# Row sums and squared deviations of x by ScalarE's accumulation in place of VectorE's statistics

### What does this kernel compute?

```python
def _layernorm(x, axis=-1, eps=1e-05):
    m = jnp.mean(x, axis=axis, keepdims=True)
    v = jnp.var(x, axis=axis, keepdims=True)
    return (x - m) / jnp.sqrt(v + eps)
...
xn = _layernorm(x, axis=-1)
...
logits = (jnp.einsum('tzd,ed->tze', x, phi_w) + phi_b).reshape(t, z, n, p)
D = jax.nn.softmax(logits, axis=3)
C = jax.nn.softmax(logits, axis=2)
X_tilde = jnp.einsum('tznp,tzd->npd', D, x)
```

### Which lines change?

The statistics of the tiles from the third group on leave VectorE. ScalarE copies each tile with a scale of one and adds up the row into `stats` (the copy goes to a place of XT that is written again later), scales four sums by -1/128, and squares each tile with the negated mean as bias, adding up the row into `mv`. The logarithm takes the 1/128 of the variance as its scale. The number of matmuls in the fill in front of the first turned maxima goes from 6 to 14.

```diff
-            MAX_FILL = 6
+            MAX_FILL = 14
...
+                        e.activation(XT[:, k, 1, :], xn(k), ACT.Copy, accum_out=stats[:, k, 0:1]).then_inc(s_bn)
+
+                def minus_mean(i):
+                    g = later_tiles(i)
+                    if g is not None:
+                        e.wait_ge(s_bn, TPB * (g + 1))
+                        e.activation(mv[:, four(g), 0], stats[:, four(g), 0], ACT.Copy, scale=-1.0 / P).then_inc(s_mean)
+
+                def tile_squares(i, j):
+                    g = later_tiles(i)
+                    if g is not None:
+                        k = g * TPB + j
+                        e.wait_ge(s_mean, i + 1)
+                        e.activation(XT[:, k, 1, :], xn(k), ACT.Square, bias=mv[:, k, 0:1],
+                                     accum_out=mv[:, k, 1:2]).then_inc(s_mv)
...
                 for i in range(-3, UNITS // TPB + 3):
+                    tile_squares(i, 2)
+                    tile_squares(i, 3)
                     max_copied(i - 2, 1)
...
                     exp_slots(i - 2, 1, 1)
+                    tile_sum(i + 1, 0)
+                    tile_sum(i + 1, 1)
                     max_copied(i - 2, 2)
...
                     normalised(i - 1, 1)
+                    tile_sum(i + 1, 2)
+                    tile_sum(i + 1, 3)
+                    minus_mean(i + 1)
                     max_copied(i - 2, 3)
                     sum_log(i - 2, 2)
                     deviation_log(i)
...
                     normalised(i - 1, 2)
+                    tile_squares(i + 1, 0)
+                    tile_squares(i + 1, 1)
                     max_copied(i - 1, 0)
...
-                        for k in range(g * TPB, (g + 1) * TPB):
-                            e.bn_stats(stats[:, k, :], xn(k)).then_inc(s_bn)
...
-                            e.bn_aggr(mv[:, k, :], stats[:, k, :]).then_inc(s_mv)
```

More of the change, by code:

```diff
@@ L292, in build @@
             s_nr = sem("p1_normalised")
+            s_mean = sem("p1_minus_mean")
             def unit(i, r):
@@ L616, in scalar1, with tile_sum @@
             def scalar1(e):
+                def tile_sum(i, j):
+                    g = later_tiles(i)
+                    if g is not None:
+                        k = g * TPB + j
+                        if j == 0 and g == FIRST:
+                            e.wait_ge(s_x[1], 16)
+                        if j == 0 and g * TPB % QX == 0:
+                            e.wait_ge(s_x[g * TPB // QX + 1], 16)
+                        e.activation(XT[:, k, 1, :], xn(k), ACT.Copy, accum_out=stats[:, k, 0:1]).then_inc(s_bn)
[5 more added lines that the diff above has]
+                def tile_squares(i, j):
+                    g = later_tiles(i)
+                    if g is not None:
+                        k = g * TPB + j
+                        e.wait_ge(s_mean, i + 1)
+                        e.activation(XT[:, k, 1, :], xn(k), ACT.Square, bias=mv[:, k, 0:1],
+                                     accum_out=mv[:, k, 1:2]).then_inc(s_mv)
                 def deviation_log(i):
@@ L620, in deviation_log @@
                         e.wait_ge(s_mv, TPB * (g + 1))
-                        e.activation(std[:, four(g)], mv[:, four(g), 1], ACT.Ln, bias=EPS[:, 0:1]).then_inc(s_std)
+                        e.activation(std[:, four(g)], mv[:, four(g), 1], ACT.Ln, bias=EPS[:, 0:1],
+                                     scale=1.0 / P).then_inc(s_std)
                 def deviation_inverse(i):
@@ L755, in vector1, with phi_second_sums, phi_second_means, minus_mean_rstd @@
             def vector1(e):
-                def statistics(i):
-                    g = later(i)
-                    if g == GROUPS_X:
+                def phi_second_sums(i):
+                    if later(i) == GROUPS_X:
                         e.wait_ge(s_phi, 48)
                         phi_sums(e, phi_second, HC)
[L761 to L765, removed]
-                        for k in range(g * TPB, (g + 1) * TPB):
-                            e.bn_stats(stats[:, k, :], xn(k)).then_inc(s_bn)
-                def moments(i):
-                    g = later(i)
-                    if g == GROUPS_X:
-                        phi_means(e, HC, 3)
[L773 to L776, removed]
-                            e.bn_aggr(mv[:, k, :], stats[:, k, :]).then_inc(s_mv)
-                def minus_mean(i):
+                def phi_second_means(i):
+                    if later(i) == GROUPS_X:
+                        phi_means(e, HC, 3)
+                def minus_mean_rstd(i):
                     g = later_tiles(i)
@@ L782, in minus_mean @@
                         e.wait_ge(s_rstd, 1 + i + 1)
-                        e.scalar_tensor_tensor(nmr[:, four(g)], mv[:, four(g), 0], -1.0, rstd[:, four(g)], ALU.mult,
+                        e.scalar_tensor_tensor(nmr[:, four(g)], mv[:, four(g), 0], 1.0, rstd[:, four(g)], ALU.mult,
                                                ALU.mult).then_inc(s_nmr)
@@ L832, in vector1 @@
                 for i in range(-3, UNITS // TPB + 3):
-                    moments(i + 1)
+                    phi_second_means(i + 1)
                     expert_sum(i - 2, 3)
                     tiles_low(i - 2)
-                    minus_mean(i)
+                    minus_mean_rstd(i)
                     expert_max(i - 1, 1, 0)
@@ L853, in vector1 @@
                     slot_max(i, 0)
-                    statistics(i + 2)
+                    phi_second_sums(i + 2)
             def gpsimd1(e):
```

### What does the profiler show before the change?

One profiled execution on the slowest core, in us unless ns is written; L12 is line 12 of the kernel. 1 busy time (PEld: TensorE's weight loads), 2 busy tenths in 40 slices (PEclk: granted clock), 3 DMA queues, 4 the chain that ended last, 5 costly groups with the idle time before them and its releaser, 6 DMA issues.

```text
span 1187.0 us, 17743 instructions
## 1 busy us (share of the span) xinstructions
PE 1150.2 (97%) x5149; PEld 795.2 (67%) x5149; DVE 1049.5 (88%) x1608; ACT 981.2 (83%) x2128; POOL 958.6 (81%) x770
## 2 busy tenths in 40 slices
PE   6999999999999999999979999999999999999996
PEld 5666666666666666666457777777777777777773
DVE  7999999999999999999756888888888888888887
ACT  5877877777676767676658999999999999999997
POOL 3999999898999999999687777878777788877741
PEclk9999999999999999999999999999999999999998
DMA  4435435434423432343744444343444434444420
GB/s 131 158 144 200 151 130 188 158 116 168 166 104 149 158 150 103 149 157 150 220 167 152 133 142 143 117 150 126 142 142 143 137 120 134 142 128 142 140 71 18
DMA packets 125263, 167.36 MB, mean 141 GB/s; under 512 B 7536, under 2 KB 102000, under 8 KB 125040
## 3 DMA queue, kind: packets, MB, share of 16 engines
q1 hardware_dynamic: 123984, 165.71, 40.9%
q10 hardware_dynamic: 1184, 0.53, 0.2%
HBM read 90.71 MB, written 75.50 MB: 140 GB/s over the span
## 4 chain that ended last, share of the span: by engine, by line
PE 44%; DVE 2%; issue 2%; ACT 1%; POOL 1%; POOLq 0%; DVEq 0%; ACTq 0%
PE ct L1229 9%; PE yac L1242 5%; PE yac L1240 5%; PE yac L1239 5%; PE at L1289 2%; PE at L1277 1%; PE at L1278 1%; PE at L1275 1%; PE at L1302 1%; PE at L1299 1%; PE at L1300 1%; PE lp L1350 1%; PE lp L1319 1%; PE lp L1311 1%; PE lp L1370 1%
## 5 line engine op out<-in xcount | busy, mean ns | idle before, releaser
L146 POOL TENSOR_TENSOR exp_slots_loaded<-exp_slots_loaded,slot_max 128x1024 f32<-128x1024 f32 x128 | 323.0, 2544 | 7.2 <-DMA exp_slots_loaded<-exp_slots 3.9
L868 POOL TENSOR_TENSOR dd<-ed,rz 128x512 f32<-128x512 f32 x256 | 267.2, 1049 | 24.8 <-ACT rz L698 23.7
L573 PE MATMUL acc<-dd,xns 128*128 128x512 f32 x512 | 261.2, 592 | 0.7 <-POOL dd L868 0.7
L1927 DVE TENSOR_TENSOR clo<-ct,chi 128x512 fp32r<-128x512 f32 x256 | 171.7, 681 | 24.6 <-ACT chi L1595 21.9
L176 POOL TENSOR_TENSOR ch<-exp_slots_loaded 128x512 f32<-128x512 f32 x128 | 165.6, 1294 | 31.4 <-ACT exp_slots_loaded L676 30.6
L805 DVE TENSOR_REDUCE mr<-lg 128x16 fp32r<-128x512 f32 x256 | 167.7, 682 | 18.9 <-PE lg L514 16.5
L667 ACT ACTIVATE ed<-lg 128x512 f32<-128x512 f32 x256 | 145.5, 594 | 40.5 <-PE lg L550 38.6
L676 ACT ACTIVATE exp_slots_loaded<-lg 128x512 f32<-128x512 f32 x256 | 145.5, 594 | 26.1 <-PE lg L559 24.2
L1595 ACT ACTIVATE chi<-ct 128x512 fp32r<-128x512 f32 x256 | 147.6, 597 | 12.6 <-PE ct L1229 9.4
L1229 PE MATMUL ct<-identity,exp_slots_loaded 128*128 128x128 f32 x1024 | 151.4, 273 | 5.5 <-POOL exp_slots_loaded L146 3.1
L821 DVE TENSOR_REDUCE zd<-ed 128x32 f32<-128x1024 f32 x128 | 154.2, 1205 | 1.5 <-ACT ed L667 1.5
(11 more groups left out here) (317 smaller groups left out, 2514.5 us busy)
## 6 DMA issues: line engine op xcount, KB each, us to landing
exp_slots<-exp_slots_loaded SPq DMA_DIRECT2D x128, 512.0 KB, 3.4
exp_slots_loaded<-exp_slots SPq DMA_DIRECT2D x128, 512.0 KB, 3.5
xns<-xn_rows SPq DMA_DIRECT2D x128, 64.0 KB, 1.9
b_xraw<-in_xT SPq DMA_DIRECT2D x16, 256.0 KB, 3.8
out_t<-b_ti SPq DMA_DIRECT2D x15, 256.0 KB, 2.1
expert_w_late<-in_expert_w SPq DMA_DIRECT2D x5, 512.0 KB, 10.9
xn_rows<-slot_sum SPq DMA_DIRECT2D x8, 256.0 KB, 2.5
expert_w_early<-in_expert_w SPq DMA_DIRECT2D x3, 512.0 KB, 6.1
```

The lines of the kernel that those rows point to most:

```text
L146: e.tensor_tensor(rows, rows, joined(SM, b)[:, h].unsqueeze(2).broadcast_to([P, TPB, GC * EPC, NP]), ALU.mult).then_inc(s_we)
L573: e.matmul(acc[k][:, :], xns[v % RX][:, :], dd[v % RX][:, bank(k)], start=tile == 0, stop=tile == NT - 1, skip_group_check=True).then_inc( ...
L868: e.tensor_tensor(dd[v % RX][:, bank(k)].rearrange("q (n p) -> q n p", p=NP), ed[v % RD][:, bank(k)].rearrange("q (n p) -> q n p", p=NP), ...
L1927: e.tensor_tensor(clo[g % RC][:, :], ct[c % 2][:, :], hi_f32(chi[g % RC][:, :]), ALU.subtract).then_inc(c_l)
```

### How fast was the old version?

| | |
|---|---|
| time, median of 3 runs | 1185.35 us (1184.81 to 1188.62) |
| profiled execution: time, span | 1189.12 us, 1187.0 us |
| first phase | to about 560 us of the span |
| busy over the span: TensorE, VectorE, ScalarE, GpSimd | 97%, 88%, 83%, 81% |
| VectorE, 100 to 200 us: bn_stats | 24 passes, 2.6 + 2.6 us |
| VectorE, 100 to 200 us: bn_aggr | 24 passes, 145 ns each, 2.1 us |

### What was expected?

The prediction took ScalarE, at about 17.0 us a round, as the new bound, level with what VectorE set before. It added 7 us for the head and 1 us for the rounds, giving 1193 us, range 1185 to 1202.

### Did it help?

New time over old: 1.0133, so slower.

The changed kernel takes 1201.95 us (1200.64 to 1203.75, 4 runs) where the kernel before takes 1186.16 us on the same chip: 15.8 us slower, ratio 1.0133 with a 95% interval of 1.012 to 1.0147.

What follows compares the result with a forecast made beforehand.

Steps and rivals of the forecast that it cites:

- In the rounds touched, VectorE sets the pace: Rounds from 100 to 200 us: VectorE busy throughout; relieving it brings at most 0.6 us a round, 3 to 6 us over 14.
- A sum costs ScalarE 0.32 us and a square 0.42 us: ScalarE's eight new passes of 128 columns, accumulator reads included: about 3.2 us a round with the small negation.
- The head loses 7 us: Head: sums, squares, 3 negations and old small passes, about 11 us, put the first copy near 28 us instead of 20.99.
- VectorE reaches the maxima 2 us earlier: Head: VectorE gets to the first maxima 2 us sooner, but their copy still waits for ScalarE.
- The longer fill spares little: Head: the low clock at 20 us (0.57) returns while TensorE waits for the copy, so the fill saves little.
- ScalarE goes from 13.8 to about 17.0 us a round: Touched rounds: ScalarE becomes the bound, level with VectorE before; rounds gain nothing or lose 0.2 us each, +1 us in all.
- Strongest way to the other side: ScalarE passes cost 0.25 us each in idle time, rounds 17.0 us, head loses 2 us: 1180 us; chance of faster 0.12.

### Why was the prediction right in its direction and wrong in its size?

**Main cause.** The change put accumulating ScalarE passes (a row sum or a sum of squares of one tile of 128 columns) directly ahead of ScalarE's copies of the turned maxima, for which TensorE waits. This made ten rounds 18.48 us long instead of 17.60 us (8.7 us in all); in the head 22 such passes moved the first copy from 20.99 to 26.92 us, and the first round lost 1.9 us more. With the same passes only moved, most of them to where ScalarE waits for TensorE, a round took 17.16 us and the kernel 1187.59 us, against 1186.93 us before the change. With no statistics of these tiles on either engine a round took 17.16 us as well. So the places of the passes cost 1.32 us a round, and VectorE's relief gave 0.44 us back.

- **"In the rounds touched, VectorE sets the pace, and its relief brings at most 0.6 us a round, 3 to 6 us in all": right.** VectorE was busy for 100 of 100 us, and without any statistics of the later tiles a round took 17.16 us instead of 17.60 us, 4.9 us over the eleven rounds that have such work behind the head.
- **"A sum costs ScalarE 0.32 us and a square 0.42 us": right, slightly high.** From start to start with the accumulator's read they take 0.29 and 0.39 us. All of them together, forecast at 3.2 us a round with the negation, add 2.5 us of ScalarE's busy time (16.1 us a round with the passes moved, 13.6 us without statistics). The pass of the sum itself lasts 294 ns in the head and 313 ns in the rounds. The Trainium skill, page "VectorE: DVE Perf Modes", in its section on the TRN2 errata, gives 350 cycles at 1.2 GHz for a ScalarE copy of 128 elements, from which I estimate 292 ns. The 294 ns in the head agree; the 313 ns in the rounds are 7% longer.
- **"The head loses 7 us, as 12 sums and 10 to 12 squares stand ahead of the first copy": right in the mechanism, slightly high for the copy.** 12 sums and 10 squares stood there, the copy came 5.9 us late, and 7.9 us were lost up to round 1. With the first three later groups (12 tiles) back on VectorE the first copy stood at 20.67 us; the loss at the last round fell from 16.2 to 8.4 us by the starts of the copies, and by the median times from 15.8 to 10.1 us.
- **"VectorE reaches the maxima 2 us earlier, but the copy waits for ScalarE": the first half failed, the second was right.** VectorE started the first maxima at 21.83 us, where it had started them at 18.01 us, because a product ahead of them in its order waited 6.1 us for ScalarE's inverse deviations. It did not set the time of the copy: TensorE had turned the maxima by 24.6 us, and ScalarE copied them at 26.92 us.
- **"The longer fill spares little, as the low clock returns while TensorE waits for the copy": right.** TensorE was granted 0.65 of its speed from 24 to 28 us and 0.50, the lower of its two levels (1.2 GHz), from 28 to 32 us, after it had stood idle for 3.2 us and 1.9 us. In the kernel before, the longer fill alone brought the clock from 20 to 24 us from 0.57 to 1.00 and the later marks 1.3 us forward.
- **"ScalarE goes from 13.8 to about 17.0 us a round: the new bound, level with VectorE's; the rounds gain nothing, or lose 0.2 us each": this step failed.** The rounds lost 0.87 us each in ten rounds, and the mechanism was another. The forecast had 1 us for all rounds; they lost 8.2 us (8.7 us, less 0.5 us in the round where the passes run out), and that is nearly the whole miss, as the 7 us forecast for the head were 7.9 us. ScalarE's busy time was 88% of 18.48 us, 16.3 us: less than forecast, and not a bound, since ScalarE was idle for 2.2 us of each round. The step compared an engine's total with the length of the round, as if the order of its work could be filled without gaps. But ScalarE and TensorE wait for each other in a ring four times a round, and a pass ahead of a copy can lengthen the ring even while ScalarE has idle time elsewhere. Two sums (0.59 us) ahead of the third copy lengthened the stretch from the copy before it by 0.6 us, and two squares (0.77 us) ahead of the first copy by 0.4 us. Two squares ahead of the second copy cost nothing, as ScalarE still waited 0.3 us for TensorE there. With the passes moved, the same work made 94% of a shorter round.
- **"Strongest way to the other side: the passes fill ScalarE's idle time and rounds fall to 17.0 us": this did not come, but it was open.** With the same passes at other places the rounds fell to 17.16 us; the head, with the first copy at 25.61 us, took that gain away: 5.3 us behind the kernel before at round 1, 0.4 us at the last.

The Trainium skill, page "Perfetto Trace Analysis", section "Optimizing Scalar/DVE Operations", says that with VectorE saturated it may make sense to offload work to ScalarE. The trace agrees as to the saturation (100% of the stretch) and the runs as to the "may": the offload is worth 0.44 us a round with the passes at one set of places (17.16 us) and costs 0.87 us at another (18.48 us). In the section "Identifying the Most-Contended Engine" the same page of the Trainium skill takes the engine with the highest occupancy (for TensorE other measures) as the one to improve first. After the change no occupancy pointed to the cause, with VectorE at 91% and ScalarE at 88% of the stretch, and it was TensorE's 13.4 us of waiting for one small copy that did.

What stays open: what holds the rounds at 17.16 us was not tried. In that kernel, from 100 to 200 us, TensorE is busy for all of that stretch by its modelled ends, and VectorE for 97%.

### What carries over to other kernels?

When work moves to an engine with idle time, look at which wait each idle stretch is, and put the work there, behind the small instruction that another engine waits for. Ahead of it the work is free only while that instruction would wait for its own operand anyway. The sum of busy times only says whether it can fit. Count what the new order puts ahead of the first step of the pipeline as a term of its own, since look-ahead work of several groups piles up there in series and the rounds that follow return it only by being shorter themselves. To see such a loss, compare a mark of each round in both traces: 5.9 us once, 1.9 us once and 0.87 us ten times tell more than any share of the span.

### What did the runs show of the hardware?

The read of ScalarE's accumulator is an instruction of its own, recorded with 185 to 212 ns behind these passes, but the next pass starts only about 0.1 us after the read starts: two sums with their reads start 0.29 us apart, of which 0.20 us lie between the start of the sum and that of its read. The rounds repeat to within 0.05 us over ten rounds, so that a difference of 0.4 us a round can be read from one profiled execution, while the part behind the last round varied by 2.9 us among six of them, one of each kernel.
